# Layer 1 attention: an early copy out of PSUM, GpSimd normalisation, and side chains spread over more key blocks

### Which function is being tuned?

```python
x = x + _layernorm(_L1_attn_ref(_layernorm(x, axis=-1), ...wq, wk_down, wv_down, wk_up, wv_up, wo))

def _L1_attn_ref(x, wq, wk_down, wv_down, wk_up, wv_up, wo):
    # 8 query heads, 2 latent KV heads of rank 32, causal
    q = (x @ wq).reshape(Bq, Tq, N_KV, N_REP, HEAD_DIM)
    k = einsum('bkhl,ld->bkhd', k_lat, wk_up); v = einsum('bkhl,ld->bkhd', v_lat, wv_up)
    scores = einsum('bqhrd,bkhd->bhrqk', q, k) * scale      # then the causal mask
    probs = softmax(scores, axis=-1)
    y = einsum('bhrqk,bkhd->bqhrd', probs, v).reshape(Bq, Tq, N_HEADS * HEAD_DIM)
    return y @ wo

def _layernorm(x, axis=-1, eps=1e-5):
    return (x - mean) / sqrt(var + eps)
```

### What does the change do?

In finish_tile the projected output is copied from PSUM to SBUF by ScalarE as soon as its matmuls are done, and that copy releases the PSUM pair. The statistics are taken from the copy, one half per step. Subtraction of the mean and multiplication by the inverse deviation move from a ScalarE activation out of PSUM to a GpSimd tensor_scalar within SBUF, and the two small GpSimd operations that made the bias go away. The buffer za becomes two. finish_max has two more empty links before its transpose, finish_tile one more before the output projection. The chains now advance straight after the scores of a step, ahead of the maximum units and of the product with V, and each chain's first link is written at once when the chain starts.

```diff
-            za = sbi("za", [128, D], F32)
+            za = [sbi("za%d" % k, [128, D], F32) for k in range(2)]
...
 (finish_max, after the two GpSimd operations on hl)
                 yield
+                yield
+                yield
                 n, ps, fr = take()
...
 (finish_tile, after the DMA transpose of on)
                 yield
                 yield
+                yield
                 n2, ps2, fr2 = take()
...
                 onT_free[i] = yy
+                cp = put("s", lambda e: e.activation(
+                    out=za[k][:], in_=ps2, func=AF.Copy, bias=0.0, scale=1.0),
+                    [yy, za_free.get(i - 2)], "s")
+                pair_free[n2] = [cp]
+                yield
                 for e2 in range(2):
                     put("v", lambda e, e2=e2: e.bn_stats(
                         out=b[:, e2 * 6:e2 * 6 + 6],
-                        in_=ps2[:, e2 * 512:e2 * 512 + 512]), [yy, ast_free.get(i - 2)])
+                        in_=za[k][:, e2 * 512:e2 * 512 + 512]),
+                        [cp, ast_free.get(i - 2)])
+                    yield
                 me.vdrain()
                 rs = rstd_of(s, put("v", lambda e: e.bn_aggr(out=s[:, 0:2], in_=b[:]),
                                     (), "v"))
-                nb = put("g", lambda e: e.tensor_tensor(
-                    out=s[:, 4:5], in0=s[:, 0:1], in1=s[:, 3:4], op=ALU.mult), [rs], "g")
-                nb = put("g", lambda e: e.tensor_scalar(
-                    out=s[:, 5:6], in0=s[:, 4:5], scalar1=-1.0, scalar2=None,
-                    op0=ALU.mult), [nb], "g")
-                nz = put("s", lambda e: e.activation(
-                    out=za[:], in_=ps2, func=AF.Identity, bias=s[:, 5:6], scale=s[:, 3:4]),
-                    [nb, za_free.get(i - 1)], "s")
-                pair_free[n2] = [nz]
+                nz = put("g", lambda e: e.tensor_scalar(
+                    out=za[k][:], in0=za[k][:], scalar1=s[:, 0:1], scalar2=s[:, 3:4],
+                    op0=ALU.subtract, op1=ALU.mult), [rs], "g")
                 ast_free[i] = nz
                 ad = put("g", lambda e: e.tensor_tensor(
-                    out=xr[k][:], in0=za[:], in1=xr[k][:], op=ALU.add), [nz, ldx], "g")
+                    out=xr[k][:], in0=za[k][:], in1=xr[k][:], op=ALU.add), [nz, ldx], "g")
...
 (the loop over steps)
                 cur = st_step(i, j)
+                advance()
                 want = len(units) * (j + 1) // (i + 1)
...
                     if pi == pj:
-                        side.append(finish_tile(pi, mm))
-                advance()
+                        gen = finish_tile(pi, mm)
+                        next(gen)
+                        side.append(gen)
                 prev = (i, j, cur)
                 if j == i:
                     if i + 2 < NT:
-                        side.append(finish_max(i + 2, nc_))
+                        gen = finish_max(i + 2, nc_)
+                        next(gen)
+                        side.append(gen)
```

### Where does the old version spend its time?

The page is one execution under the profiler, slowest core; times in us unless marked ns, Lnnn a source line. Parts: engine busy times, 40 slices in busy tenths (PEclk is TensorE's granted clock), DMA queues, the critical chain, the costliest instruction groups (busy, mean ns, idle before and its releaser), DMA issues.

```text
span 4471.6 us, 51922 instructions; the slowest of 8 cores (4436.0 to 4471.6 us)
## 1 busy us (share of the span) xinstructions
PE 3574.8 (80%) x16088; PEld 1576.2 (35%) x16088; DVE 2551.4 (57%) x3120; ACT 1585.4 (35%) x2210; POOL 790.5 (18%) x1143
## 2 busy tenths in 40 slices
PE   5877787772798888898516777888888699999998
PEld 2333333320343333343203333333333244444443
DVE  3433233332677777777526667767776166666664
ACT  3244544540223432234213445556566511111111
POOL 0100011122232333322202211111000011111111
PEclk9998898885899999899758889889999899999999
DMA  7566676656555555555363221111100133333332
GB/s 223 118 169 165 163 188 154 166 148 179 132 134 141 151 146 146 134 137 146 101 179 93 69 64 52 40 52 35 30 22 30 35 80 87 88 88 88 88 88 57
DMA packets 632492, 492.74 MB, mean 110 GB/s; under 512 B 528032, under 2 KB 552608, under 8 KB 631840
## 3 DMA queue, kind: packets, MB, share of 16 engines
q1 hardware_dynamic: 576928, 338.40, 30.4%
q10 hardware_dynamic: 55296, 151.02, 11.5%
HBM read 276.86 MB, written 83.89 MB: 81 GB/s over the span
## 4 chain that ended last, share of the span: by engine, by line
PE 44%; DVE 17%; DMA 11%; issue 7%; ACT 7%; SPq 5%; POOL 4%; DVEq 4%; ACTq 2%; POOLq 0%
PE psS L1300 11%; PE psO L1355 6%; PE psP L1355 6%; DVE a_mx L829 4%; PE psS L820 4%; PE psP L922 3%; DVEq L1096 3%; DMA xt<-xres 3%; PE psS L387 3%; DVE st L1324 3%; SPq L1345 3%; PE psO L902 2%; DVE h L1337 2%; DVE hq L1341 1%; PE psO L456 1%
## 5 line engine op out<-in xcount | busy, mean ns | idle before, releaser
L829 DVE TENSOR_REDUCE a_mx<-psS 128x1 f32<-128x1024 f32 (+3 forms) x536 | 636.9, 1205 | 216.1 <-PE psS L820 169.8
L1300 PE MATMUL psS<-w1q,xqT 128*128 128x512 fp8e4 x2048 | 493.1, 402 | 188.2 <-DVE h L1310 117.6
L1300 PE MATMUL psS<-a_w1q,xqT 128*128 128x512 fp8e4 x2048 | 450.8, 381 | 30.8 <-DMA xqT<-xq 25.1
L910 ACT ACTIVATE a_pT<-psO 128x512 bf16<-128x512 f32 x704 | 398.7, 598 | 174.5 <-PE psO L902 157.4
L1317 ACT ACTIVATE h<-psS,st 128x1024 f32<-128x1024 f32 x128 | 142.5, 1114 | 717.5 <-PE psS L1300 674.3
L1324 DVE TENSOR_REDUCE st<-h 128x1 f32<-128x4096 f32 x64 | 282.8, 4419 | 178.2 <-ACT h L1317 111.3
L820 PE MATMUL psS<-a_kTm,a_qz 128*128 128x512 bf16 (+3 forms) x1152 | 353.4, 394 | 37.6 <-ACT a_za L981 16.1
L1315 ACT ACTIVATE h<-h 128x1024 f32<-128x1024 f32 x128 | 135.3, 1057 | 679.4 <-DVE h L1310 658.5
L1300 PEld LDWEIGHTS psS<-w1q,xqT 128*128 128x128 bf16 x2048 | 207.2, 102 | 469.7 <-issue 260.2
L922 PE MATMUL psP<-a_pT,a_vz 128*128 128x512 bf16 x1056 | 343.7, 407 | 1.5 <-ACT a_oT L932 1.2
L1300 PEld LDWEIGHTS psS<-a_w1q,xqT 128*128 128x128 bf16 x2048 | 200.8, 98 | 276.3 <-issue 36.8
(11 more groups left out here) (202 smaller groups left out, 5008.7 us busy)
## 6 DMA issues: line engine op xcount, KB each, us to landing
b_stg<-w1T ACTq DMA_DIRECT2D x64, 512.0 KB, 4.4
b_stg<-w2T ACTq DMA_DIRECT2D x64, 512.0 KB, 4.2
xt<-xres SPq DMA_DIRECT2D x64, 512.0 KB, 3.9
stg<-w1T ACTq DMA_DIRECT2D x64, 512.0 KB, 4.4
stg<-w2T ACTq DMA_DIRECT2D x64, 512.0 KB, 4.3
b_xt<-x SPq DMA_DIRECT2D x32, 512.0 KB, 5.2
b_xr<-x SPq DMA_DIRECT2D x32, 512.0 KB, 4.2
xres<-b_yz SPq DMA_DIRECT2D x32, 512.0 KB, 3.1
```

What stands on the lines that cost most here:

```text
L829: pair_free[k] = [put("v", lambda e: e.tensor_reduce(out=dst, in_=view(ps), axis=AX.X, op=ALU.max), [mm, mx_free.get(i - 2)], "v")]
L910: st_free[n] = put("s", lambda e, g=g, n=n: e.activation(out=pT[p][:, g * 512:g * 512 + 512], in_=stp[n], func=AF.Exp, bias=0.0, scale=1.0 ...
L1300: mm = put("t", lambda e, half_=half_, dc=dc: e.matmul(ps[:, half_ * 512:half_ * 512 + 512], xqT[k][:, dc, :], w1q[:, dc, c * 1024 + half_ ...
```

### What were the times without the change?

| what | value |
|---|---|
| time, median of three runs | 4483.28 us |
| the profiled execution's own time | 4473.09 us |
| its span (slowest of 8 cores) | 4471.6 us |
| spans of the cores | 4436.0 to 4471.6 us |
| mean granted TensorE clock, by core | 0.902 to 0.906 |
| busy: TensorE, VectorE, ScalarE, GpSimd | 80%, 57%, 35%, 18% |
| chain that ended last, by engine | PE 44%, DVE 17%, DMA 11%, issue 7%, ACT 7% |
| first and last normalisation on ScalarE (line 981) | 2381.0 and 3535.2 us |

### What was predicted before the run?

TensorE was taken as the busiest engine, VectorE close behind, with TensorE's losses coming from the side chains. The terms 90 + 40 + 35 - 60 gave a gain of 105 us, so 4378 us, range 4315 to 4430.

### Faster or slower?

Change in run time: -3.5%.

The kernel takes 4330.55 us, the median of five runs (4315.78 to 4432.95), against 4481.41 us for the kernel before in the same comparison. The ratio is 0.9647 with a 95% interval of 0.9604 to 0.9689, so about 158 us are gone, with 139 to 177 us as the bounds of that interval.

A forecast was written before the change was run, and what follows sets the result against it.

The forecast's parts named there:

- the three gains: Attention stage, TensorE: 90 us from waits for exponentials or the PSUM pair, 40 from the maximum's transposes, 35 from the clock.
- the payback: Attention stage: minus 60 us, as part of the gain turns into waits for VectorE's reductions and for a finished tile's copy.
- 90 to go: Normalisation at line 981 in ScalarE's queue: the early copy removes 90 of TensorE's 122 us of waits.
- The 1 us a tile: ScalarE's queue: exponentials behind the early copy lose perhaps 1 us a tile, as it takes about as long as the old activation.
- 40 were to go: Transposes of the maximum: more distance ends 40 of the 47.9 us that they wait for GpSimd.
- three more steps of distance: Ahead of the maximum's transposes: the added distance that should end 40 us of waits for GpSimd.
- 35 us for the clock: TensorE: fewer stalls give 35 us back in clock, estimated from a clock of 0.89 in one window.
- 60 us paid back in new waits: TensorE: minus 60 us in waits for VectorE's reductions and at a finished tile's transposes, now closer behind their copy.
- the first and the third: New TensorE waits named inside the 60 us: for VectorE's reductions, and for the copy before a finished tile's transposes.
- GpSimd's longer work fits: Normalisation on GpSimd: the longer work fits, as GpSimd is busy 24 of 200 us.
- The rival: Side matmuls ahead of maximum units and product with V stall both, some 6 us a tile; near 4515 us; slower: 0.04.

### Why was the prediction right?

The forecast was 4378 us in a range of 4315 to 4430; the kernel takes 4330.55 us. The direction and the mechanism were right. The gain was forecast at 105 us and measured at 158 (ratio 0.9647), so the sizes were off. Part of the closeness is luck: on one core the three gains were forecast 71 us too low together and the payback 21 us too low, and the two errors partly cancel.

The main cause of the shorter time: the normalisation of a finished tile waited for statistics from VectorE and four small GpSimd operations, 178 us in 31 tiles. During that wait it held two things, ScalarE's queue with the exponentials behind it and one of two PSUM pairs, and either alone was enough to stop TensorE for some 3.5 us a tile. The change releases both: the copy frees the pair, and taking the normalisation off ScalarE frees the queue. With the copy and the GpSimd normalisation alone, two runs took 4349 and 4356 us against 4468 for the kernel before beside them, and the attention stage of one core was 120.6 us shorter, where the whole change made it 156.0 us shorter. With the queue held again and the pair free, TensorE waited 92.6 us for exponentials and the ratio to before was 0.9955; with the pair held and the queue free, it waited 95.8 us for the pair and the ratio was 0.9889. With both free, the waits for both together are under 3 us and the ratio is 0.9647. Most of the rest came from the longer distance ahead of the maximum's transpose: with the longer distances and the new place of the chains alone, the stage was 41.4 us shorter. The Trainium skill ("TensorE: Matmul & The Clock Gate", "Architectural detail: the array is 16× 32×32, not 1× 128×128") says that the queues of ScalarE, VectorE and GpSimd are strictly first in, first out, and that TensorE only pulls weight loads ahead. The traces agree: with the queue held, ScalarE stood idle for 3.61 us before the normalisation, and an exponential whose scores had been done started 4.79 us later, behind it.

Point by point:

- Right, but too small: of 122 us of waits for exponentials or for the held pair I expected 90 to go, since the copy would still cost the exponentials about 1 us a tile. Measured on one core (core 7), 122.2 us became 2.6. The copy takes 1.02 us, but TensorE's waits for exponentials came to 0.8 us in the whole stage; it has a spare score bank and a product with V to do meanwhile. The 1 us a tile was a cost that nothing in the trace stood for.
- Right in mechanism: of the 48 us that the maximum's transpose waited for GpSimd, 40 were to go; 50.4 us became 2.7. Two more waits at the same transpose (6.5 us for VectorE's reductions, 3.8 for a GpSimd operation of the other chain) went as well. The step was told wrongly in one detail: it spoke of three more steps of distance, and the program has three advances between the GpSimd operations and the transpose where it had one, so two more. With the distances and the place alone the ratio was 0.9907 (0.9850 to 0.9964), some 42 us.
- Mis-sized: 35 us for the clock. TensorE's busy time in the stage fell by 58.2 us for the same matmuls, with the granted clock of the stage at 0.96 instead of 0.90. This term was estimated from a single window of 200 us whose clock stood at 0.89; the stage's whole busy time of 941.6 us was the right base, about 6% of it.
- Mis-sized in the other direction: 60 us paid back in new waits. The waits for VectorE's reductions grew by 38.6 us, those for the DMA transpose of the output by 28.3, and those for the accumulator's copy came new with 14.1, so 81 us. The forecast had named the first and the third, but not the second.
- The forecast that GpSimd's longer work fits was right, though its new operation takes 3.80 us: with the normalisation on ScalarE, late enough that it seldom waits, the ratio is 0.9631 (0.9610 to 0.9653) beside 0.9647 (0.9604 to 0.9689), so GpSimd neither made the gain nor cost much of it.
- The rival, that the side matmuls, now ahead of the maximum units and of the product with V, stall both by 6 us a tile, did not come about: with the chains back at the end of the step the ratio is 0.9631 (0.9513 to 0.9748) and the stage 1015.6 us against 1017.5.

In sum on core 7, 119.6 + 57.7 us of waits went, 81 came, 58.2 us of busy time went with the clock, and a few waits of under 10 us moved: 155 us of a stage of 1174. The time came out 47 us below the point forecast because the gains were taken too low, the copy's by 30 us, the distance's by 18 and the clock's by 23, and the payback by 21.

Left open: the longer distances were tried only together, and how much of the clock's 58 us belongs to which stall was not separated. The granted clock of the stage on core 4 was 0.90 before, 0.94 with the copy and the GpSimd normalisation alone, 0.91 with the distances and the place alone, and 0.96 with both. Why TensorE waits 28 us more at the DMA transpose is open too. GpSimd's longer work is not enough of a reason: the queue that issues the DMAs waited longer for the GpSimd addition after the change (403.9 us, 239.3 before), but it also did with the chains back at the end of the step (393.5 us) and with the pair held (375.9 us), and there TensorE's wait at the transpose was 18.6 and 18.3 us, against 40.2 in the full change and 23.0 with the normalisation late on ScalarE, all on core 4.

### What carries over to other kernels?

A short instruction that waits for a chain through other engines costs what it holds, not what it does: look for the queue and for the buffer that it holds, and free both in the same move. Here the wait shifted from one to the other when only one was freed, and the last releaser in the list of waits named only one. Copy out of PSUM at once and put the dependent step some links later; in this kernel it made no measurable difference which of two engines with room to spare did it. When stalls of some microseconds go, count the clock as a term of its own, taken over the whole stage.

### What did the runs show of the hardware?

GpSimd's tensor_scalar with two operations on 128x1024 f32, one tensor input, took 3.80 us (3.79 to 3.81), and its tensor_tensor of the same shape, two inputs, 2.35 us (median):

```profile
L986 POOL TENSOR_SCALAR a_za<-a_za,a_ast x32: 3792/3802/3807, 2366.4 to 3374.5; 128x1024 f32<-128x1024 f32 x32
L990 POOL TENSOR_TENSOR a_xr<-a_za,a_xr x32: 2337/2347/2526, 2370.4 to 3378.5; 128x1024 f32<-128x1024 f32 x32
```

The Trainium skill ("GPSIMD Engine Reference", "Engine selection") has one-input operations of GpSimd at roughly line rate and two-input ones about twice as slow as on VectorE. Here the one-input form with two scalars is the slower by 1.6 times, and the measurement decides. The same normalisation took ScalarE 1.20 us out of PSUM and 1.24 us within SBUF, and the plain copy out of PSUM 1.02 us.

After a stall of about 4 us TensorE ran for some time at the lower of its two clocks, 1.2 GHz in place of 2.4 GHz. In one tile of the kernel whose normalisation stood on ScalarE right behind its statistics, TensorE stood still for 4.09 us. The stretch before that (2905.0 to 2908.65 us) has a granted clock of 1.00, the one right behind it (2912.74 to 2916.3) 0.52, and the next (2916.3 to 2930.0) again 1.00. Four matmuls of the maximum took 1.91 us right behind the stall, and later in the same tile pairs of them stand in 0.59 us. The Trainium skill ("TensorE: Matmul & The Clock Gate", "What's actually happening") describes a clock that falls to 1.2 GHz when the array is idle and returns to 2.4 GHz with activity; the rows agree with it.
